# Weighted sums of a similarity layer: fp32 sums in adjacent pairs, and the last two by column halves

## What was changed

Whole steps of groups 1 to 7 become the last two of each group (before: the fourth and the eighth); the last four of a layer stay whole. Two whole sums run one after the other (2 and 3, 4 and 5, 6 and 7 of group 0, then 6 and 7 of each group), behind the similarities of both. Per layer 24 steps are whole instead of 25, and VectorE squares 13 steps instead of 14. The last two sums of a layer go, half the columns after the other, into banks 4 and 6; VectorE adds bank 5 (the rest of the last group) while they run, then bank 4, with statistics of its columns, then bank 6 with the last statistics.

```diff
+LAST_APART = 2
+LAST_BANKS = (4, 6)
+WHOLE_TOGETHER = 2
 def is_whole(step):
-    return step < STEPS or step % (STEPS // HALVES) == STEPS // HALVES - 1 or step >= LSTEPS - LAST_WHOLE
+    return step < STEPS or step % STEPS >= STEPS - WHOLE_TOGETHER or step >= LSTEPS - LAST_WHOLE
+def sums_together(step):
+    if step < WHOLE_TOGETHER or not is_whole(step):
+        return (step,)
+    return () if step % WHOLE_TOGETHER else (step, step + 1)
...
-                for part in range(2):
-                    epilogue(GROUPS - 1, part)
-                dve.wait_ge(y_used, (layer + 1) * GROUPS)
-                statistics(CHUNKS - 1)
-                link(statistics(CHUNKS))
+                def add_last(bank, within, nth):
+                    group = GROUPS - 1
+                    rows, first = half_of(group // CHUNKS), group % CHUNKS * BANK
+                    cols = slice(first + within.start, first + within.stop)
+                    for part in range(2):
+                        nc.vector.scalar_tensor_tensor(
+                            out=X[rows, cols], in0=PS[part * C:(part + 1) * C, bank, within],
+                            scalar=y_unscale[rows, layer:layer + 1], in1=X[rows, cols], op0=ALU.mult,
+                            op1=ALU.add).then_inc(last_added, 1)
+                        dve.wait_ge(last_added, (layer * 3 + nth) * 2 + part + 1)
+                dve.wait_ge(pv_done, (layer + 1) * LSTEPS - LAST_APART)
+                add_last(4 + (GROUPS - 1) % 2, slice(0, BANK), 0)
+                for n, within in enumerate(WITHIN_HALVES):
+                    dve.wait_ge(last_half_summed, layer * 2 + n + 1)
+                    add_last(LAST_BANKS[n], within, n + 1)
+                    ins = statistics(CHUNKS - 1 + n)
+                dve.sem_inc(y_used, 1)
+                link(ins)
...
+                def last_sums():
+                    group = GROUPS - 1
+                    pe.wait_ge(y_used, layer * GROUPS + group)
+                    pe.wait_ge(relu_done, (layer + 1) * LSTEPS * 2)
+                    for cols, bank in zip(WITHIN_HALVES, LAST_BANKS):
+                        for step in range(LSTEPS - LAST_APART, LSTEPS):
+                            wait_squared(pe, layer, step)
+                            for jj in range(STEP_TILES):
+                                half, tile = divmod(step % STEPS * STEP_TILES + jj, HTILES)
+                                ins = mm(PS[half_of(jj % 2), bank, cols], TW[:, half, tile, :],
+                                         Pp[step % P_SLOTS][:, jj * BANK + cols.start:jj * BANK + cols.stop],
+                                         start=(step == LSTEPS - LAST_APART and jj < 2),
+                                         stop=(step == LSTEPS - 1 and jj >= STEP_TILES - 2))
+                            if bank == LAST_BANKS[-1]:
+                                ins.then_inc(pv_done, 1)
+                        if bank == LAST_BANKS[0]:
+                            ins.then_inc(last_half_summed, 1)
+                    pe.wait_ge(pv_done, (layer + 1) * LSTEPS)
+                    pe.sem_inc(last_half_summed, 1)
...
-                for step in range(LSTEPS):
-                    for similar in range(0 if step == 0 else step + AHEAD, min(step + AHEAD + 1, LSTEPS)):
-                        similarities(similar)
-                    if is_whole(step):
-                        whole_weighted_sums(step)
-                    else:
-                        weighted_sums(step)
+                similar = 0
+                for first in range(LSTEPS - LAST_APART):
+                    for step in sums_together(first):
+                        while similar < min(sums_together(first)[-1] + AHEAD + 1, LSTEPS):
+                            similarities(similar)
+                            similar += 1
+                        if is_whole(step):
+                            whole_weighted_sums(step)
+                        else:
+                            weighted_sums(step)
+                last_sums()
```

More of the change, by code:

```diff
@@ L264, in build @@
         t_ready, thi_ready, tlo_ready = sem("t_ready"), sem("thi_ready"), sem("tlo_ready")
+        last_half_summed, last_added = sem("last_half_summed"), sem("last_added")
         s_ready, relu_done, sq_done, whole_ready, ph_done, pl_ready, pv_done, y_used, tw_ready = (
@@ L667, in epilogue @@
                     else:
-                        dve.wait_ge(epi_step, at + 1)
+                        dve.wait_ge(epi_step, layer * (GROUPS - 1) + group + 1)
                     nc.vector.scalar_tensor_tensor(
@@ L925, in whole_weighted_sums @@
                                  Pp[step % P_SLOTS][:, jj * BANK:(jj + 1) * BANK], start=(p == 0 and jj < 2),
-                                 stop=(p == STEPS - 1 and jj >= STEP_TILES - 2))
+                                 stop=(step in (LSTEPS - LAST_APART - 1, group * STEPS + STEPS - 1) and jj >= STEP_TILES - 2))
                     ins.then_inc(pv_done, 1)
-                for step in range(LSTEPS):
-                    for similar in range(0 if step == 0 else step + AHEAD, min(step + AHEAD + 1, LSTEPS)):
-                        similarities(similar)
-                    if is_whole(step):
-                        whole_weighted_sums(step)
-                    else:
-                        weighted_sums(step)
+                similar = 0
[9 more added lines that the diff above has]
+                last_sums()
             group_means(LAYERS + 2)
```

## The program it belongs to

```python
def _L1_conv_ref(x, W):            # L2 is the same with its own W
    t = jnp.einsum('bhwc,cd->bhwd', x, W).reshape(B, hw, C)
    xf = x.reshape(B, hw, C)
    inv_norm = jax.lax.rsqrt(jnp.maximum(jnp.sum(xf * xf, axis=-1, keepdims=True), EPS))
    xn = xf * inv_norm
    sim = jnp.einsum('bic,bjc->bij', xn, xn)
    sim = jnp.power(jax.nn.relu(sim), GAMMA)      # GAMMA = 2
    y = jnp.einsum('bij,bjc->bic', sim, t)
    return y.reshape(B, H, Wd, C)
...
x = x + _L0_conv_ref(_gn(x), L0_conv_kernel, L0_conv_bias)
x = x + _L1_conv_ref(_gn(x), L1_conv_W)
x = x + _L2_conv_ref(_gn(x), L2_conv_W)
x = x + _L3_conv_ref(_gn(x), L3_conv_W_in, L3_conv_conv_w, L3_conv_conv_b, L3_conv_W_out)
```

## Baseline

| | |
|---|---|
| measured time, median of 3 runs (range) | 530.59 us (529.74 to 531.1) |
| the profiled execution: time, span of its slowest core | 528.98 us, 527.2 us |
| TensorE busy | 516.4 us, 98% of the span |
| ScalarE busy | 448.7 us, 85% |
| VectorE busy | 433.2 us, 82% |
| steps of the two layers, from the first to the last sum | about 50 to 275 and 285 to 509 us |
| eight f16 matmuls in the stream, start to start | 1.73 us |
| granted TensorE clock in the loops | 1.00 |

### Its profile

The page is one execution under the profiler, slowest core; times in us unless marked ns, Lnnn a source line. Parts: engine busy times, 40 slices in busy tenths (PEclk is TensorE's granted clock), DMA queues, the critical chain, the costliest instruction groups (busy, mean ns, idle before and its releaser), DMA issues.

```text
span 527.2 us, 6352 instructions; the slowest of 8 cores (524.9 to 527.2 us)
## 1 busy us (share of the span) xinstructions
PE 516.4 (98%) x2520; PEld 232.9 (44%) x2520; DVE 433.2 (82%) x379; ACT 448.7 (85%) x418; POOL 42.6 (8%) x38
## 2 busy tenths in 40 slices
PE   7999999999999999999999999999999999999996
PEld 6484334444444444444466334444444444444444
DVE  3769858979997999979558938979999799979825
ACT  2349988999999999999947988999999999999944
POOL 3107500000000000000004800000000000000001
PEclk8989999999999999999999999999999999999999
DMA  8201100000000000000000200000000000000000
GB/s 216 76 1 30 41 1 1 0 1 0 1 0 2 1 1 0 0 1 0 2 1 17 54 0 1 1 1 1 1 0 1 0 1 0 1 1 1 1 0 21
DMA packets 5181, 6.33 MB, mean 12 GB/s; under 512 B 1248, under 2 KB 3616, under 8 KB 5152
## 3 DMA queue, kind: packets, MB, share of 16 engines
q1 hardware_dynamic: 5152, 5.93, 4.3%
HBM read 3.83 MB, written 0.26 MB: 8 GB/s over the span
## 4 chain that ended last, share of the span: by engine, by line
PE 95%; DVE 1%; DMA 1%; ACT 1%; issue 0%; SPq 0%
PE PS L910 26%; PE PS L894 22%; PE PS L895 21%; PE PS L924 17%; PE PS L780 2%; PE PS L821 2%; PE PS L744 2%; PE PS L829 1%; DMA consts<-in_constants_dram 1%; PE PS L952 1%; DVE X L669 1%; PE PS L845 1%; PE PS L945 0%; PE PS L756 0%; SPq L297 0%
## 5 line engine op out<-in xcount | busy, mean ns | idle before, releaser
L438 ACT ACTIVATE R<-PS 128x1024 f32<-128x1024 f32 x256 | 250.5, 1052 | 26.0 <-PE PS L895 26.0
L894 PE MATMUL PS<-XS 128*128 128x512 f16 x512 | 194.4, 380 | 0.3
L447 ACT ACTIVATE P<-R 128x2048 f32<-128x2048 f32 x100 | 194.2, 1945 | 0.0
L895 PE MATMUL PS<-XR,XS 128*128 128x512 f16 x512 | 194.0, 379 | 0.0
L650 DVE TENSOR_TENSOR Pl<-P,Ph 128x2048 f16<-128x2048 f32 x78 | 178.8, 2292 | 2.7
L646 DVE CAST Ph<-P 128x2048 f16<-128x2048 f32 x78 | 95.2, 1221 | 38.9 <-ACT P L447 37.7
L910 PE MATMUL PS<-Ph,TS 128*128 128x512 f16 x312 | 118.2, 379 | 0.0
L910 PE MATMUL PS<-Pl,TS 128*128 128x512 f16 x312 | 118.2, 379 | 0.0
L924 PE MATMUL PS<-P,TW 128*64 128x512 f32 x400 | 95.1, 603 | 0.0
L894 PEld LDWEIGHTS PS<-XS 128*128 128x128 f16 x512 | 50.0, 98 | 91.6 <-ACT R L438 18.4
L895 PEld LDWEIGHTS PS<-XR,XS 128*128 128x128 f16 x512 | 50.1, 98 | 53.9
(11 more groups left out here) (111 smaller groups left out, 197.3 us busy)
## 6 DMA issues: line engine op xcount, KB each, us to landing
strips<-in_strips_dram SPq DMA_DIRECT2D x3, 512.0 KB, 11.1
XR<-XS SPq DMA_DIRECT2D x20, 64.0 KB, 2.0
X<-in_x_dram SPq DMA_DIRECT2D x4, 256.0 KB, 4.0
strips<-in_strips_dram SPq DMA_DIRECT2D x1, 640.0 KB, 8.8
XS<-XR SPq DMA_DIRECT2D x8, 64.0 KB, 1.9
out_dram<-X SPq DMA_DIRECT2D x4, 64.0 KB, 2.0
placed<-in_placed_dram SPq DMA_DIRECT2D x1, 224.5 KB, 9.9
consts<-in_constants_dram SPq DMA_DIRECT2D x1, 213.0 KB, 6.1
```

What stands on the lines that cost most here:

```text
L438: nc.scalar.activation(Rr[step % R_SLOTS][:, e * 2 * BANK:(e + 1) * 2 * BANK], PS[:, bank:bank + 2, :].rearrange("p z n -> p (z n)"), ACT. ...
L447: nc.scalar.activation(Pp[step % P_SLOTS], Rr[step % R_SLOTS], ACT.Square).then_inc(sq_done, 1)
L894: mm(PS[:, bank, :], keys, XS[:, queries], start=True, stop=False)
L895: ins = mm(PS[:, bank, :], keys, XR[:, queries], start=False, stop=True)
```

## A guess before measuring

The prediction took TensorE to set the pace in a layer's main loop, ScalarE close behind. Pairing 4.4 us plus tail 1.6 made 6.0 at best, less about 1 for stalls: 525.4 us, range 522.6 to 529.2.

## Measured

New time over old: 0.9958, so close to no change.

| | before | after |
|---|---|---|
| measured time, median of 4 runs (range) | 530.29 us (529.74 to 531.1) | 527.73 us (527.59 to 528.04) |
| ratio, 95% interval | | 0.9958 (0.9945 to 0.997) |
| start of one aggregation of statistics to the next, second layer | 241.38 to 241.42 us (eight cores) | 240.33 to 240.35 us |

The kernel became 2.6 us faster, about half of what was forecast (525.4 us, which is 4.9 less than 530.29). The time between two aggregations of statistics is the cleanest measure here: it agrees on the eight cores within 0.04 us, while the first aggregation of the program comes at 26.2 to 27.9 us from core to core before the change. In the second layer it fell by 1.04 us.

What follows compares the result with a forecast made beforehand.

Steps and rivals of the forecast that it cites:

- The price: Whole sums on TensorE: 1.96 us alone, 1.715 for a further one behind the first, so going in and out costs 0.25 us.
- Nine visits fewer per layer: Main loop: first group from eight visits to five, groups 1 to 6 from twelve to six; 2.2 us per layer.
- About 1 us taken off for stalls: Main loop: ScalarE has half the time to empty the fourth bank pair, squares wait longer for slots; about 1 us lost.
- The tail: Behind a layer's last matmul: half the columns left for VectorE's additions and statistics; gain 1.0 us per layer, less some 0.2.
- 1.0 was estimated: VectorE behind the last matmul: additions 1.54 us and statistics 0.75 fall to about 1.25, a gain of 1.0 per layer.
- the 0.2 allowed for it: Last sums of a layer on TensorE: some 0.2 us per layer lost to shorter matmuls and more weight loads.
- The strongest way to be slower: Main loop: ScalarE has no room, 18 pairs each stall TensorE 0.5 us or more, 9 us; about 534 us; slower 0.07.

## Looking back

### Why the prediction was right in direction and wrong in size

The forecast was 525.4 us, the kernel took 527.73 (530.29 before). The main cause of the shortfall: paired sums 2 and 3 of each layer make TensorE wait for GpSimd, 1.67 to 1.70 us by the profile in each of the two layers. With pairing begun at step 4 instead, and nothing else changed, the wait is gone, the second layer takes 238.75 us from one aggregation of statistics to the next instead of 240.34, and the kernel took 523.98 us, 0.989 of the kernel before instead of 0.9958.

- The price, 0.25 us more for a whole sum entered alone than for one behind another: right. With every pair before step 60 undone the second layer took 240.81 us, with eight more pairs 238.75: 0.257 us per pair. By the Trainium skill, page "TensorEngine Tiling (Array Packing)", section "Key Properties", changing the tiling mode drains TensorE; a whole sum uses 64 columns of weights at a time where the f16 matmuls around it use 128, and the trace fits that, with 0.25 us for in and out together. Whole sums are also fp32, and no run here parts the change of type from the change of tiling.
- Nine visits fewer per layer, 4.4 us in two layers, all on TensorE's path: the step that failed. Eight of the nine pairs brought it. The ninth, steps 2 and 3, asks for the similarities of step 7 before sum 2 instead of behind it. At that moment GpSimd is still making the low half of the last 512 keys: in the second layer it starts at 297.41 us and takes 3.08, TensorE asks at 298.72, and the similarities start at 300.55. In the kernel before, sum 2 covered that time. So this pair cost 1.59 us net in the second layer (240.34 - 238.75), or about 1.85 with its own 0.257 counted. The prediction priced group 0 like a group in the middle of the loop; there all keys exist, while in group 0 they are still being made.
- About 1 us taken off for stalls, because ScalarE would have half the time to empty the banks and slots would stay taken longer: the wrong engine, and too little, for the pair that waits for GpSimd cost about 3.2 us net in the two layers (2 x 1.59). None of TensorE's waits in the loop, with pairs or without, was for relus or squares, though ScalarE's busy time in the same 27 us rose from 26.21 to 26.46. The slots did make others wait: ScalarE's squares stood 2.4 us in all behind whole sums, at no cost to TensorE.
- The tail, 0.8 us per layer, 1.6 in all: nearly right up to the aggregation, too much as a whole. The halves end the aggregation 0.74 us sooner, counted from the end of the layer's last similarity (11.31 us before, 10.57 after). But the products that keep TensorE occupied stand ahead of the next normalisation in its queue. They delayed the product behind the aggregation from 0.35 to 0.62 us after it behind the first layer, and from 0.34 to 0.82 behind the second. Of that, 0.16 us reached the first similarity of the second layer and some 0.4 us the end of the execution. About 0.9 us of the 1.6 are left. With seven of these products instead of ten behind the second layer, the product started 0.34 us after the aggregation, and the 0.4 us at the end came back.
- Within the tail, additions and statistics behind the last sum fell from 2.36 us to 1.50, a gain of 0.86 where 1.0 was estimated, and the two sums by halves took 3.62 us where two more whole ones would cost 2 x 1.715 = 3.43, close to the 0.2 allowed for it.
- The strongest way to be slower, that ScalarE has no room and each pair stalls TensorE, 534 us: it did not happen. With pairs from step 4 on TensorE waits for no relu and no square, and eight pairs shorten the second layer by 2.06 us.

The second layer then adds up: 9 x 0.257 saved, 1.85 lost to GpSimd, 0.58 gained by the tail (0.74, less the 0.16 by which the layer starts later) make 1.04 us; measured were 1.04 (241.39 to 240.35). The terms of the pairs are themselves differences between runs of this layer; what the sum checks is that the tail's term, read from the timelines, closes it. The whole cannot be read so finely. The ratio's interval allows 1.6 to 2.9 us. In the first layer the cores differ by more than a microsecond, and its most frequent value fell by 1.13 us (242.10 to 240.97); with 1.04 in the second and 0.4 given back at the end the traces make 1.8 us, inside that interval; why the medians differ by 2.6 stays open.

### What to carry to other kernels

When sums are put together, whatever feeds them is asked for earlier: look, at every place where the order changes, for the producer whose result was just in time, above all in the first group of a stage, where operands are still being made. What a pair saves was the same wherever its keys were ready, what it waited for was not, so price the first group on its own. And when a tail becomes shorter, shorten the work that was put there to fill it.

### What the runs showed of the hardware that was not expected

GpSimd's low part of 512 keys comes in two lengths, 1.49 and 3.1 us, and the one that TensorE waits for is a long one. Timeline of the changed kernel, second layer, GpSimd and then VectorE:

```profile
293.86 1.49 POOL L371 TENSOR_TENSOR XS<-Xn,XR 64x512 f16<-64x512 f32 x1
295.31 2.02 POOL L369 TENSOR_TENSOR XR<-Xn,ones 64x512 f16<-64x512 f32 x1
297.41 3.08 POOL L371 TENSOR_TENSOR XS<-Xn,XR 64x512 f16<-64x512 f32 x1
```

```profile
292.80 1.53 DVE L624 CAST TS<-TW 128x1024 f16<-128x1024 f32 x1
294.37 2.07 DVE L626 TENSOR_TENSOR TS<-TW,TS 128x1024 f16<-128x1024 f32 x1
296.35 3.13 DVE L670 TENSOR_TENSOR P<-R 128x2048 f32<-128x2048 f32 x1
...
301.08 1.22 DVE L626 TENSOR_TENSOR TS<-TW,TS 128x1024 f16<-128x1024 f32 x1
306.15 2.29 DVE L670 TENSOR_TENSOR P<-R 128x2048 f32<-128x2048 f32 x1 [3.34 <-PE PS L971]
```

The long one starts while VectorE makes its square of step 3. That square takes 3.13 us here and 2.29 in step 7, with GpSimd idle; L626 takes 2.07 us beside GpSimd and 1.22 with GpSimd idle. The short one had started before the L626 beside it, and there it is VectorE's instruction that became longer. So in this stretch, of two such instructions the later one is lengthened, on either engine, as if it had to let the earlier one end. The Trainium skill, page "GPSIMD Engine Reference", section "1. Specifications", says that GpSimd shares its SBUF interfaces with VectorE and contends with instructions that have two SBUF inputs; the lengths here agree. That the wait would be short if ScalarE made this square was not tried, so how much of it is contention stays open; that the order of the sums exposes it is shown.
